# Shared FFN in whole token tiles, part of the closing sums moved to GpSimd, and a second fold of three chunks in a mixed attention and mixture-of-experts kernel

**Profiler page.** The page is one execution under the profiler, slowest core; times in us unless marked ns, Lnnn a source line. Parts: engine busy times, 40 slices in busy tenths (PEclk is TensorE's granted clock), DMA queues, the critical chain, the costliest instruction groups (busy, mean ns, idle before and its releaser), DMA issues.

```text
span 403.7 us, 6530 instructions
## 1 busy us (share of the span) xinstructions
PE 365.3 (91%) x1888; PEld 294.2 (73%) x1888; DVE 212.1 (53%) x661; ACT 133.5 (33%) x407; POOL 276.8 (69%) x305
## 2 busy tenths in 40 slices
PE   1999999899899997899999999999999989999930
PEld 1989898899798764577777777777777667777720
DVE  4798959979988863233333333333333333333364
ACT  4333342232233662233333333333333223333200
POOL 8889998678772304367777778776877778786410
PEclk9999999999999986999999999999999999999975
DMA  8999999001001011289999999998999985555689
GB/s 272 391 363 330 247 256 270 27 2 66 0 2 67 1 65 52 81 219 267 264 269 250 250 264 256 257 250 251 259 255 249 246 207 89 89 89 72 118 232 335
DMA packets 45361, 75.96 MB, mean 188 GB/s; under 512 B 4912, under 2 KB 27952, under 8 KB 45200
## 3 DMA queue, kind: packets, MB, share of 16 engines
q1 hardware_dynamic: 33040, 56.68, 45.2%
q0 software_dynamic: 12288, 18.88, 25.0%
HBM read 57.81 MB, written 17.73 MB: 187 GB/s over the span
## 4 chain that ended last, share of the span: by engine, by line
PE 66%; DVE 13%; DMA 10%; ACT 4%; issue 4%; POOL 2%; SPq 1%; DVEq 0%; POOLq 0%
PE bank L1035 24%; PE bank L1060 18%; DMA routed_sum<-prod,slot_token 6%; PE bank L1047 4%; DVE prod L452 4%; PE bank L937 4%; PE bank L1070 3%; DVE rank_hot L560 3%; PE bank L924 2%; PE bank L926 2%; PE bank L925 2%; PE bank L992 2%; DMA kv<-routed_sum 2%; DMA qT<-token_rows,slot_token 2%; ACT prod L828 1%
## 5 line engine op out<-in xcount | busy, mean ns | idle before, releaser
L408 POOL DMA_INDIRECT routed_sum<-prod,slot_token x64 | 101.4, 1585 | 40.8 <-issue 14.6
L1035 PE MATMUL bank<-w_sb,xn 128*128 128x352 f32 x256 | 86.5, 460 | 1.3 <-DVE he L593 0.8
L398 POOL DMA_INDIRECT qT<-token_rows,slot_token x64 | 67.9, 1061 | 28.7 <-issue 14.6
L593 DVE TENSOR_TENSOR he<-ge,bank 128x176 f32<-128x176 f32 x93 | 31.4, 338 | 102.3 <-ACT ge L811 102.3
L811 ACT ACTIVATE ge<-bank 128x176 f32<-128x176 f32 x93 | 29.4, 317 | 146.4 <-PE bank L1035 146.4
L344 POOL TENSOR_TENSOR kv<-kT 128x256 f32<-128x256 f32 (+1 forms) x128 | 67.9, 560 | 8.2 <-PE bank L926 8.1
L1060 PE MATMUL bank<-wb_sb,xn 96*128 96x256 f32 x256 | 65.9, 379 | 0.0
L1035 PEld LDWEIGHTS bank<-w_sb,xn 128*128 128x128 f32 x256 | 48.3, 190 | 18.9 <-issue 2.0
L452 DVE TENSOR_TENSOR prod<-bank,qT 128x128 f32<-128x128 f32 (+1 forms) x192 | 50.7, 325 | 7.7 <-PE bank L926 6.5
L604 DVE TENSOR_SCALAR prod<-bank,qT 128x256 f32<-128x256 f32 x64 | 31.0, 484 | 35.1 <-PE bank L1060 32.5
L1060 PEld LDWEIGHTS bank<-wb_sb,xn 96*128 96x128 f32 x256 | 43.5, 190 | 3.5
(11 more groups left out here) (107 smaller groups left out, 460.3 us busy)
## 6 DMA issues: line engine op xcount, KB each, us to landing
w_sb<-in_wa SPq DMA_DIRECT2D x64, 352.0 KB, 5.2
wb_sb<-in_wb SPq DMA_DIRECT2D x64, 192.0 KB, 5.4
routed_sum<-blank SPq DMA_DIRECT2D x2, 2176.0 KB, 20.4
token_rows<-rows SPq DMA_DIRECT2D x16, 160.0 KB, 1.9
T<-in_taps SPq DMA_DIRECT2D x4, 512.0 KB, 6.9
T<-routed_sum SPq DMA_DIRECT2D x4, 512.0 KB, 5.1
X<-in_x SPq DMA_DIRECT2D x1, 1536.0 KB, 12.4
kT<-in_ctx SPq DMA_DIRECT2D x1, 1536.0 KB, 15.6
```

The costliest lines, as they stand in the source:

```text
L398: pool.indirect_dma_start(out=xe[:, s, :], out_offset=None, in_=xf_dram, in_offset=bass.IndirectOffsetOnAxis(ap=slot_token[:, e:e + 1], ax ...
L408: pool.indirect_dma_start(out=acc_dram[i], out_offset=bass.IndirectOffsetOnAxis(ap=slot_token[:, e:e + 1], axis=0), in_=ye[:, e % YE_R, :] ...
L593: dve.tensor_tensor(he[:, i % 2, 0:FI], ge[:, i % 2, :], HH[i % 2][:, FI:2 * FI], ALU.mult).then_inc(he_ready, 1)
L1035: last = pe.matmul(HH[i % 2][:, 0:2 * FI], lhsT=xeT[:, e % 2, k, :] if routed else xfT(e // 2, k), rhs=w_sb[:, e % WR, k * 2 * FI:(k + 1) ...
```

**Starting point.**

| What | us |
| --- | --- |
| median of 3 executions (lowest, highest) | 406.85 (406.02, 409.75) |
| profiled execution, its own time | 405.72 |
| its span in the trace | 403.7 |
| PE busy | 365.3 (91%) |
| GpSimd (POOL) busy | 276.8 (69%) |
| VectorE (DVE) busy | 212.1 (53%) |
| fold of a chunk, on GpSimd / on VectorE, 128 x 1024 | 2.364 / 1.317 |
| the chain of waits is on PE without a gap in the two last shared items ahead of the experts | from 158.48 to 164.52 |
| an addition of one group of four tiles at the end, on VectorE | 1.23 |

**Reference program.**

```python
# x, ctx: (16, 128, 256); L = 256 positions, 16 heads of 8 channels
def _L0_xattn_ref(k, v, q, ssm_kernel, D, head_dim):          # k = v = ctx, q = layernorm(x)
    kv = jnp.einsum('bhil,bhjl->bijhl', k_, v_)               # 8x8 products per head
    y = irfft(rfft(kv, n=2*L) * rfft(ssm_kernel, n=2*L))[..., :L]   # causal convolution along l
    out = y + kv * D[None, None, None, :, None]
    out = jnp.einsum('bijhl,bhil->bjhl', out, q_)             # the sum over i
    return jnp.transpose(out, (0, 2, 1, 3)).reshape(B, H * head_dim, L)

def _L0_ffn_ref(x, gate_w, w1, w2, w3, sw1, sw2, sw3):        # 64 experts, top 6, capacity 128
    scores = softmax(xf @ gate_w.T);  gate_vals, idx = top_k(scores, 6)
    # routed: per expert e a table of up to 128 token rows, in order of arrival
    h = silu(xe @ w1[e].T) * (xe @ w3[e].T);  ye = h @ w2[e].T    # inner width 176
    routed = sum over the 6 chosen experts of gate value * ye
    z = silu(xf @ sw1.T) * (xf @ sw3.T) @ sw2.T               # shared FFN, inner width 352
    return routed + z

x = x + xattn(ctx, ctx, layernorm(x)); x = x + ffn(layernorm(x))   # 2048 tokens of 256
```

**Change tried.**

- The shared FFN is done by whole tiles after its first four items: both up projections of a tile, then three transposes of 128 columns (before, two of 96 for each half) and three down matmuls over 128 rows each with a repacked weight `sw2t` (before, two over 96 rows for each half), and one addition to X for a tile. Two tiles are done (as four halves) ahead of the experts, ten tiles among them, four behind the last.
- Of the closing sums, X plus the second routed sum of groups 0 to 2 and the last addition of group 1 go to GpSimd, and may run while the last four tiles are computed. VectorE adds group 0 before it finishes the last tile. The groups are stored in the order 0, 2, 1, 3.
- The ring of weights has 14 slots for 16.
- Chunks 5, 9 and 13 are folded a second time, on GpSimd, and two identity matmuls for four sum them, one pair later. The first folds of chunks 4, 6 and 7 go from GpSimd to VectorE.

```diff
-WR = 2 * BLK
+WR = 14
 XR = BLK
 YE_R = 8
-FOLD_BY_DVE = (0, 1, 2, 3, 5, 9, 13)
+FOLD_BY_DVE = (0, 1, 2, 3, 4, 5, 6, 7, 9, 13)
...
-F_FIRST = 6
+TWICE = (5,9,13)
+SUM_AT = [CH * (c + 1) + (2 if c % CPG == CPG - 1 or c not in TWICE else 3) for c in range(CHUNKS - 1)]
+
+F_FIRST = 4
 F_TANH = 3
-F_LAST = 5
-F_ALL = 2 * B
+F_LAST = 4
+OUT_ORDER = (0, 2, 1, 3)
 
 
 def work_order():
 
     items = [(False, f) for f in range(F_FIRST)]
-    mid = F_ALL - F_FIRST - F_LAST
+    first, mid = F_FIRST // 2, B - F_FIRST // 2 - F_LAST
     f = 0
     for e in range(E):
         items.append((True, e))
         while f < mid and (f + 1) * (E - 4) <= (e - 1) * mid:
-            items.append((False, F_FIRST + f))
+            items.append((False, first + f))
             f += 1
-    items += [(False, n) for n in range(F_FIRST + f, F_ALL)]
+    items += [(False, n) for n in range(first + f, B)]
     return items
 
 
 ITEMS = work_order()
 AT = {e: i for i, (routed, e) in enumerate(ITEMS) if routed}
-
-
-def build(nc, x, ctxT, taps, dskip, gateT, wa, wb, sw13, sw2, out):
+UPS = []
+for _i, (_routed, _n) in enumerate(ITEMS):
+    UPS.append([sum(len(_u) for _u in UPS) + _k for _k in range(1 if _routed or _i < F_FIRST else 2)])
+ITEM_OF = [_i for _i, _u in enumerate(UPS) for _ in _u]
...
-        heT = xn[:, 2:4, :].rearrange("p i (k c) -> p i k c", c=P)
...
+        heT = kv_flat[:, 6 * P:12 * P].rearrange("p (i k c) -> p i k c", i=2, c=P)
+        w_flat = w_sb[:, :, :].rearrange("p r c -> p (r c)")
...
                 return kT[:, g, :, :].rearrange("p a c -> p (a c)").rearrange("p (t d) -> p t d", d=L)
-            return kv_flat[:, 0:GB * L].rearrange("p (t d) -> p t d", d=L)
+            return w_flat[:, 0:GB * L].rearrange("p (t d) -> p t d", d=L)
...
-            for g in range(GROUPS):
-                sp.wait_ge(sum1, g + 1)
+            for g in OUT_ORDER:
+                sp.wait_ge(whole_sum[g], 1)
                 sp.dma_start(out.rearrange("b p d -> p b d")[:, g * GB:(g + 1) * GB, :], A0(g)).then_inc(s_out, 16)
...
+            def quarter(c):
+
+                if c in FOLD_BY_DVE:
+                    pool.wait_ge(dve_half, folds_before(c, True) + 1)
+                else:
+                    pool.wait_ge(pool_half, folds_before(c, False) + 1)
+                n = CH * LA * PAIRS // 4
+                part = prod_flat[:, (c % 2) * 4 * n:(c % 2) * 4 * n + 2 * n]
+                pool.tensor_tensor(part[:, 0:n], part[:, 0:n], part[:, n:2 * n], ALU.add).then_inc(quartered, 1)
...
-                if n % CH == CH - 1 and n >= 2 * CH - 1 and n // CH - 1 not in FOLD_BY_DVE:
-                    half(n // CH - 1)
+                if n % CH == CH - 1 and n >= 2 * CH - 1:
+                    if n // CH - 1 not in FOLD_BY_DVE:
+                        half(n // CH - 1)
+                    if n // CH - 1 in TWICE:
+                        quarter(n // CH - 1)
...
             pool.sem_inc(last_add, 1)
+            pool.wait_ge(ye_ready, len(ITEMS) - F_LAST)
+            for g in range(GROUPS - 1):
+                pool.wait_ge(a_in[1][g], 16)
+                pool.tensor_tensor(A1(g), A1(g), X[:, g * GB:(g + 1) * GB, :], ALU.add).then_inc(half_sum[g], 1)
+            pool.wait_ge(a_in[0][1], 16)
+            pool.wait_ge(half_sum[1], 1)
+            pool.tensor_tensor(A0(1), A0(1), A1(1), ALU.add).then_inc(whole_sum[1], 1)
...
-            def hidden(i):
-                dve.wait_ge(ge_ready, i + 1)
-                if i >= 2:
-                    dve.wait_ge(he_tr, i - 1)
-                dve.tensor_tensor(he[:, i % 2, 0:FI], ge[:, i % 2, :], HH[i % 2][:, FI:2 * FI], ALU.mult
+            def hidden(u):
+                dve.wait_ge(ge_ready, u + 1)
+                if u >= 2:
+                    dve.wait_ge(he_tr, ITEM_OF[u - 2] + 1)
+                dve.tensor_tensor(he[:, u % 2, 0:FI], ge[:, u % 2, :], HH[u % 2][:, FI:2 * FI], ALU.mult
                                   ).then_inc(he_ready, 1)
...
                 else:
-                    if e % 2:
+                    if i < F_FIRST and e % 2:
                         dve.wait_ge(ye_ready, i)
-                    t = e // 2
+                    t = e // 2 if i < F_FIRST else e
                     dve.tensor_tensor(X[:, t, :], X[:, t, :], YE(i)[:, 0:L], ALU.add).then_inc(ye_ready, 1)
...
-            hidden(4)
             finish(3)
-            for i in range(5, F_FIRST):
-                hidden(i)
-                finish(i - 1)
-            finish(F_FIRST - 1)
             hidden(F_FIRST)
             for i in range(F_FIRST, len(ITEMS)):
                 if i + 1 < len(ITEMS):
-                    hidden(i + 1)
+                    for u in UPS[i + 1]:
+                        hidden(u)
                 if i > F_FIRST:
                     finish(i - 1)
+
+            def whole(g):
+                dve.wait_ge(a_in[0][g], 16)
+                dve.wait_ge(half_sum[g], 1)
+                dve.tensor_tensor(A0(g), A0(g), A1(g), ALU.add).then_inc(whole_sum[g], 1)
+
+            whole(0)
             finish(len(ITEMS) - 1)
+            whole(2)
             dve.wait_ge(ye_ready, len(ITEMS))
-            for g in range(GROUPS):
-                dve.wait_ge(a_in[1][g], 16)
-                dve.tensor_tensor(A1(g), A1(g), X[:, g * GB:(g + 1) * GB, :], ALU.add).then_inc(sum0, 1)
-            for g in range(GROUPS):
-                dve.wait_ge(a_in[0][g], 16)
-                dve.wait_ge(sum0, g + 1)
-                dve.tensor_tensor(A0(g), A0(g), A1(g), ALU.add).then_inc(sum1, 1)
+            dve.wait_ge(a_in[1][GROUPS - 1], 16)
+            dve.tensor_tensor(A1(GROUPS - 1), A1(GROUPS - 1), X[:, B - GB:B, :], ALU.add
+                              ).then_inc(half_sum[GROUPS - 1], 1)
+            whole(GROUPS - 1)
...
-                if n % CH == 2:
-                    evac_o(n // CH - 1)
+                if n in SUM_AT:
+                    evac_o(SUM_AT.index(n))
...
-            silu(4)
-            evac_hidden(4)
-            for i in range(5, F_FIRST):
-                silu(i)
-                evac_hidden(i)
             evac_rows(0)
             silu(F_FIRST)
             evac_rows(1)
             for i in range(F_FIRST, len(ITEMS)):
                 if i + 1 < len(ITEMS):
-                    silu(i + 1)
+                    for u in UPS[i + 1]:
+                        silu(u)
                 if i + 2 < len(ITEMS) and ITEMS[i + 2][0]:
                     evac_rows(ITEMS[i + 2][1])
                 evac_hidden(i)
...
             def sum_over_i(c):
-                if c in FOLD_BY_DVE:
+                if c in TWICE:
+                    pe.wait_ge(quartered, TWICE.index(c) + 1)
+                elif c in FOLD_BY_DVE:
                     pe.wait_ge(dve_half, folds_before(c, True) + 1)
                 else:
                     pe.wait_ge(pool_half, folds_before(c, False) + 1)
                 if c:
                     pe.wait_ge(o_ready, c)
-                n = HD // 2
+                n = HD // 4 if c in TWICE else HD // 2
...
-            def up(i):
+            def up(u):
+                i = ITEM_OF[u]
                 routed, e = ITEMS[i]
-                if i >= 2 and i - 2 < F_TANH:
-                    pe.wait_ge(us_ready, i - 1)
-                    pe.wait_ge(gs_ready, i - 1)
-                elif i >= 2:
-                    pe.wait_ge(he_ready, i - 1 - F_TANH)
-                if i < 2:
-                    pe.wait_ge(y_used, NH - 1 + i - 1)
+                tile, half = (e // 2, e % 2) if i < F_FIRST else (e, u % 2)
+                if u >= 2 and u - 2 < F_TANH:
+                    pe.wait_ge(us_ready, u - 1)
+                    pe.wait_ge(gs_ready, u - 1)
+                elif u >= 2:
+                    pe.wait_ge(he_ready, u - 1 - F_TANH)
+                if u < 2:
+                    pe.wait_ge(y_used, NH - 1 + u - 1)
                 if routed:
                     pe.wait_ge(xeT_ready, e + 1)
                     pe.wait_ge(w_in[e % BLK], 16 * (e // BLK + 1))
-                elif e // 2 >= B - GB:
+                elif tile >= B - GB:
                     pe.wait_ge(xfT_ready, 2 * GROUPS)
                 for k in range(2):
-                    last = pe.matmul(HH[i % 2][:, 0:2 * FI], lhsT=xeT[:, e % 2, k, :] if routed else xfT(e // 2, k),
+                    last = pe.matmul(HH[u % 2][:, 0:2 * FI], lhsT=xeT[:, e % 2, k, :] if routed else xfT(tile, k),
                                      rhs=w_sb[:, e % WR, k * 2 * FI:(k + 1) * 2 * FI] if routed
-                                     else sw13_sb[:, e % 2, k, :], start=k == 0, stop=k == 1)
+                                     else sw13_sb[:, half, k, :], start=k == 0, stop=k == 1)
                 last.then_inc(up_done, 1)
 
             def hidden_in(i):
-                wait_he(pe, i + 1)
+                wait_he(pe, UPS[i][-1] + 1)
                 if i == F_FIRST:
                     pe.wait_ge(ex_ready, B)
                 if i:
```

(71 more changed lines are left out.)

**Effect.** The edit cost 0.76% of the run time.

The changed kernel took 409.51 us in the median of 20 executions, against 406.84 for the kernel before in 20 executions beside it; the ratio is 1.0076 with a 95% interval from 1.0046 to 1.0105. It is slower, by 0.8%. The ratio is of the fast executions alone, as some executions of either kernel run at a lower granted clock and take longer. The profiled execution took 407.40 us with a span of 405.3 (405.72 and 403.7 before).

The account below looks back on a forecast made before the run. The prediction took TensorE to bound the kernel from 170 to about 360 us, then the adds. PE's end and the last add's landing, both earlier, shorten the span by about 14 us: from 406.85 to 393.0 us, range 387 to 401.

Parts of the forecast that it names:

- The cost of PE's work: TensorE's shared FFN among the experts: a whole tile costs 4.00 us against 4.54 for two halves.
- The start of the expert stage: Ahead of the first expert: two halves filled 6 us of the chain; taking them away gains 3 to 4 us.
- GpSimd's pace: Expert stage: GpSimd needs 3.11 us per expert, PE's new mean is 3.16; last gather 14 to 17 us earlier.
- PE's full 50 of 50 us: Expert stage: TensorE was taken to bound the kernel from 170 to about 360 us, then the adds.
- The folds: First stage: PE saves 2.6 us, VectorE gets three folds of 1.32 us; 0 to 1 us gained.
- The closing stretch: After the last add lands near 374: loads end 8.3 us later, addition (1.23) and store follow; span near 389 to 390.
- The strongest way to the other side: VectorE limits first stage (+4), hidden parts stall PE (+14), GpSimd's additions end last: about 409 us; slower had chance 0.03.

**Why the prediction was wrong.**

The main cause: the time hangs on GpSimd's chain of gathers and adds, in the kernel before already, and the change made PE faster but not that chain. An add waits until the add two before it, into the same sum in DRAM, has landed, and the last add for the one just before it. From the first add to the last gather GpSimd took 189.8 us in the kernel before and 193.8 in the changed one. With the adds spread over four sums instead of two, and every gather and add still issued, it took 181.3 us in both; GpSimd's waits for landings in the changed kernel fell from 17.4 to 1.2 us, and that kernel took 0.976 of the kernel before instead of 1.008. With two sums the last add landed at 390.05 us in the changed kernel and at 389.66 in the kernel before, although PE had 9.2 us less to do.

Point by point:

- **The cost of PE's work** was right. I had put a whole tile of the shared FFN at 4.00 us against 4.54 for two halves; its pieces measured 2.37 + 0.33 + 1.31 = 4.01, and PE's busy time fell from 365.3 to 356.1 us.
- **The start of the expert stage** was right in size: I had counted 3 to 4 us of gain from taking two items away ahead of the first expert, out of 6 us in the chain of waits, of which two copies on ScalarE were 0.8. The first add was issued at 169.9 instead of 173.1. The row transposes began at 159.17 instead of 164.52, 5.35 us earlier, but in the changed kernel the first expert's up projection took 2.70 us instead of 1.44: PE stood waiting for the gather, and it was granted half its speed, the 1.2 GHz level, from 155 to 163 us, where the kernel before was at full speed again from 162 us on, ahead of its first expert. The Trainium skill, "TensorE: Matmul & The Clock Gate", section "What's actually happening", says that a gate sets TensorE's clock by how busy the engine has been; the low clock of these rows, with PE waiting for the gather, agrees.
- **GpSimd's pace is the step that failed.** I put one expert at 3.11 us on GpSimd: 1.59 for the add, 1.06 for the gather, 0.46 for gaps. That is less than PE's new mean of 3.16, so by my own figures GpSimd would have kept up, and I expected its last gather 14 to 17 us earlier. It came 0.7 us later. First, the gaps were too small. The profile books a gap as "issue" only if nothing else ended in it; in undisturbed stretches each of the two instructions has 0.30 us ahead of it, whatever name it has. Two adds in a row started at 173.17 and 176.43 in the changed kernel: 3.26 us for an expert. Without waits the stretch takes 181.3 us, as the run with four sums shows, 7 us more than 56 times my 3.11. Second, and more, I left out the waits. The profile of the kernel before lists 5.4 us of waits for landings in the expert stage, of which I carried none into the sum, and even that is too little, as some of these waits stand under other names. By the lengths of the stretch (189.8 and 193.8 us with two sums, 181.3 with four) the landings cost 8.5 us in the kernel before and 12.5 in the changed one. The 4.0 us more used up the 3.3 gained at the start, and 0.7 besides.
- **Why PE's full 50 of 50 us misled me.** I took PE to bound the expert stage because it was never idle from 170 to 300 us. With 28 of the 64 adds left out, where PE has no break, PE needs 3.27 us for an expert and its share of the shared FFN in the kernel before and 3.18 in the changed one (the mean distance of VectorE's scalings of the experts' rows, fourth to last); GpSimd needs 3.26 without a wait. In the kernel before the two were level, and the waits for landings put GpSimd behind: from the fourth add on to the last gather, each add was issued 2.5 to 10.7 us after VectorE had finished its rows. Eight slots of gathered rows hid this from PE. The last add was issued at 383.6, some 8 us after PE had computed the last expert (PE's end at 386.7 less five items of 2.27 us is 375.4). The faster PE ran these slots empty and then waited for rows: from 200 to 350 us it was busy 139.9 us, 148.5 before, and it ended at 390.8 instead of the 380 that I had forecast. With the 28 adds left out, PE was busy 50.0 of 50 us again in the changed kernel, which then took 394.89 us against 402.07 for the kernel before treated likewise. So the gain of the change is there, 7 us, once GpSimd has room. With four sums the ratios were 0.976 and 0.984, on two chips and with intervals that overlap.
- **The folds**, for which I had forecast a gain of 0 to 1 us, cost a little by the traces. PE's busy time from 40 to 70 us fell from 29.37 to 28.67 as reckoned, but VectorE's rose from 25.33 to 27.49 of the 30, and the first stage ended some 0.6 us or more later in each of the four profiled executions with the new folds (131.5 to 131.7 us) than in any of the four with the old ones (129.9 to 130.9). In the time of the whole kernel this can't be seen: with the old folds put back, the changed kernel took 1.0106 of the kernel before (1.004 to 1.0173), where with the new ones it is 1.0076 (1.0046 to 1.0105).
- **The closing stretch** was a second, smaller miss. I took the time from the landing of the last add to the end as before, 14.0 us; it was 15.25. This 1.2 us and the 0.4 by which the last add landed later are the difference of the two profiles, 1.6 us of span. In the changed kernel VectorE added X and the second sum of the last group only after the last addition of another group, so the last store was issued 11.3 us after the landing of the last add, 9.6 before. With that sum put first it was issued after 10.0 us, but the stores then went out bunched, and the stretch stayed at 15.3. So the order alone does not explain the 1.2 us. The same trace shows VectorE's additions slowed from 1.21 to 2.39 and 1.97 us beside GpSimd's, ending 1.1 us after GpSimd's ended. The Trainium skill, "SBUF — State Buffer", section "SBUF: two separate sides", says that VectorE, with two operands from SBUF, and a GpSimd instruction that reads SBUF exclude each other from a shared pair of ports for the length of an instruction; these ends agree. What the slowed additions, the order and the stores each cost was not separated.
- **The strongest way to the other side**, as I named it, was whole tiles stalling PE by over 1 us each through their late hidden parts. That did not happen: with 28 adds left out PE had no break. I had put this case at about 409 us, and that the measured 409.51 lies beside it is chance. The way by which the kernel did come out slower, the landings, was in the profile of the kernel before and not among my rivals.

What stays open: why the landings cost the changed kernel 12.5 us and the kernel before 8.5. The median landing of adds was 5.7 us from 200 to 300 us in both, which is about what GpSimd's pace leaves (6.52 us for two experts less the 0.78 from a landing to the next add), so every slower landing is lost time. But a second profile of the same expert stage, that of the changed kernel with VectorE's closing sums reordered, took 190.7 us from the first add to the last gather, so part of the 4 us can be chance. And the two profiles differ by 1.6 us of span, where the ratio of 20 executions each says 3.1 us. One part is visible: both first gathers started at 155.9, but the changed kernel was granted full speed from 130 to 150 us and the kernel before 0.91. At 0.91 the changed kernel's first gather came at 157.5, and at full speed that of the kernel before (with four sums) at 154.6.

**What to carry to other kernels.**

When one engine is busy all the time, look at the pace of the others per item, with the gaps between their instructions and their waits in it, before you make that engine faster: a queue of several slots hides that a second engine is level with it. A wait that the rows list for the serial chain belongs in the sum. And the last transfer's landing, not the last computation, is the end to reckon back from: here two more sums in DRAM took the changed kernel from 1.008 to 0.976 of the kernel before, where 9 us less work for PE brought no gain. That form left two sums out of the output. A complete one has eight more loads of 512 KB and as many additions (1.2 us each on VectorE); the four loads of the last sum were 8.7 us from the landing of the last add to the landing of the last load, so a good part of the gain may go again. No run tried it.

**What the runs showed of the hardware.**

An indirect add of 128 rows of 1 KB kept GpSimd 1.59 us and landed 3.7 to 7.6 us after it was issued: near 3.8 once the last weights had landed (337 us in the changed kernel), 5.2 to 6.3 at the median of stretches of 50 us while they streamed in (170 to 320 us, both kernels), and 6.04 for the last add, beside the loads of the first sum. With the gather between (1.06 us) and 0.30 us ahead of each, GpSimd got through one add and one gather in 3.26 us at best. The Trainium skill, "Perfetto Trace Analysis", section "Per-instruction lifecycle: what the profiler-reported window actually captures", says that such an instruction ends in the profile when its descriptors are generated and not when the data has moved; the 1.59 us beside the landings agree. That an accumulating DMA must wait for the earlier one that touches the same bytes is a rule in "DMA: Bandwidth & Descriptors" of the Trainium skill, section "Rules for kernel authors"; no run here tried it without the wait.
